# Two ternary feed-forward networks on one core: one power for four variances, the second normalization on ScalarE, longer lags, and turned weights kept from the first call

## The chip, the core and the metric

The kernel runs on one core of a Trainium2 chip. The core has five engines that run side by side, each through its own list of instructions in order: TensorE (PE, matrix products and transposes), VectorE (DVE), ScalarE (ACT), GpSimd (POOL) and SyncE (SP, which here only starts DMAs). They wait for one another by semaphores. The metric is the device time of one execution in microseconds (us), from a median of three runs.

## The reference, cut to what matters

The kernel is a chain of eight layers over 8192 tokens of 128 features. The change touches layers six and eight, which are the same network with the same weights (`x` is 16 x 512 x 128, `W_fc` 512 x 128, `W_proj` 128 x 512, all fp32):

```
def absmean(W):                                  # ternary weights: -1, 0, 1
    gamma = mean(abs(W)) + 1e-6
    return sign(W / gamma) * minimum(round(abs(W / gamma)), 1.0)

def layernorm(x, w, b):
    mu = mean(x, -1); var = mean((x - mu) ** 2, -1)
    return (x - mu) * rsqrt(var + 1e-5) * w + b

def ffn(x):                                      # x: normalized rows
    h = gelu(x @ absmean(W_fc).T)                # exact gelu, 512 wide
    h = layernorm(h, ln_w, ln_b)
    return h @ absmean(W_proj).T

x = x + ffn(_layernorm(x))                       # layer six ("ffn15")
x = x + state_space(_layernorm(x))               # layer seven ("ssm")
x = x + ffn(_layernorm(x))                       # layer eight ("ffn17")
```

## The kernel before

The rows stay in SBUF as 64 tiles of 128 tokens x 128 features (`X`; after layer seven the rows are in another buffer, which the trace calls `ssm_X`). `ternary_ffn` is called twice, with layer seven between, and each call has two parts.

The first part makes the weights. SP loads them; DVE reduces their absolute values (L300), a product with a matrix of ones sums them over the partitions (L376), DVE makes the ternary values (L307, L308), PE turns them (L379, L381), and DVE copies them out of PSUM as `wfcT` and `wpjT`, the latter scaled by `ln_w` (L310 to L314). The product of `ln_b` with the turned weights is `offset` (L385, L316), which is added to every row. The second call does all of it again.

The second part is a pipeline over the 64 tiles, written out in full. Each engine has a list of stages with a lag each, and `in_turn` (L264) walks steps 0, 1, 2, ...: in step s it issues each stage for tile s minus its lag, in the order of the list. The engines wait only for semaphores, so a step is no common clock; it is the order on each engine.

One tile takes this way. DVE: `token_stats` (L320 to L324: statistics, mean and variance, variance + EPS). POOL: `rstd` (L353: that one column to the power -1/2), `norm_x` (L362). PE: `turn_x` (L392, a transpose). ACT: `copy_xT` (L420). PE: `expand` (L397, 512 columns). ACT: `gelu` (L425). DVE: `g_stats` (L329 to L333). POOL: `rstd2` (L357). DVE: `norm_g` (L338). PE: `turn_g` (L403, four transposes). ACT: `copy_gT` (L430). PE: `contract` (L410, four products). DVE: `add` (L345, onto the row). POOL also adds `offset` to the row (`bias_x`, L368). An fp32 product is recorded as two passes, so `expand` is two records and `contract` eight; a transpose is one. Nearly all buffers have two slots (`t % 2`), and a stage that writes slot t waits until the reader of tile t-2 is done.

The orders and lags before are: DVE `add` 6, `norm_g` 4, `g_stats` 3, `token_stats` 0; POOL `rstd2` 3, `bias_x` 2, `rstd` 0, `norm_x` 0; PE `contract` 5, `turn_g` 4, `expand` 2, `turn_x` 1; ACT `copy_gT` 4, `gelu` 2, `copy_xT` 1. In the first call SP also stores three quarters of the rows as they are finished and loads them back in another order for layer seven.

Of the kernel before, what the change touches and what calls it, by code (L numbers as in the profile page):

```python
# [11 lines left out]
P = 128  # L12
# [199 lines left out]
def ternary_ffn(core, name, w_fc, ln_w, ln_b, w_proj, given=None):  # L212
# [4 lines left out]
    WEIGHT_EPS = 1e-6  # L217
    with ExitStack() as ctx:
# [51 lines left out]

        with nc.Block() as block:
            @block.sync
            def _(sp):
                sp.dma_start(wfc[:], w_fc.rearrange("(c p) d -> p c d", p=P)).then_inc(loaded, 16)
                sp.dma_start(wpj[:], w_proj.rearrange("d (c p) -> d c p", p=P)).then_inc(loaded, 16)
                with nc.allow_non_contiguous_dma(reason="small vectors"):
                    sp.dma_start(lnw[:], ln_w.rearrange("(c p) -> p c", p=P)).then_inc(loaded, 16)
                    sp.dma_start(lnb[:], ln_b.rearrange("(c p) -> p c", p=P)).then_inc(loaded, 16)
# [12 lines left out]
            def _(dve):  # L291
                n = [0]

                def done(ins):
                    n[0] += 1
                    ins.then_inc(prep, 1)
                    dve.wait_ge(prep, n[0])
                dve.wait_ge(loaded, 64)
                for k, w in enumerate((wfc, wpj)):
                    done(nc.vector.tensor_reduce(mean_abs[:, k:k + 1], w[:], AX.XY, ALU.add, apply_absolute_value=True))  # L300
                dve.wait_ge(prep_pe, 1)
                done(nc.vector.tensor_scalar(bound[:, 0, :], ps_a[0][:, 0:2], 1.0 / (H * D), WEIGHT_EPS, ALU.mult, ALU.add))
                done(nc.vector.tensor_scalar(bound[:, 1, :], bound[:, 0, :], -0.5, None, ALU.mult))
                done(nc.vector.tensor_scalar(bound[:, 0, :], bound[:, 0, :], 0.5, None, ALU.mult))
                for k, w in enumerate((wfc, wpj)):
                    flat = w[:].rearrange("p c d -> p (c d)")
                    done(nc.vector.tensor_scalar(low[:], flat, bound[:, 1, k:k + 1], None, ALU.is_lt))  # L307
                    done(nc.vector.scalar_tensor_tensor(flat, flat, bound[:, 0, k:k + 1], low[:], ALU.is_gt, ALU.subtract))  # L308
                dve.wait_ge(prep_pe, 2)
                done(nc.vector.tensor_copy(wfcT[:], ps_h[0][:, 0:H]))  # L310
                done(nc.vector.tensor_copy(wpjT_raw[:].rearrange("p c d -> p (c d)"), ps_h[1][:, 0:H]))
                for c in range(HC):
                    done(nc.vector.tensor_scalar(wpjT[:, c, :], wpjT_raw[:, c, :], lnw[:, c:c + 1], None, ALU.mult))  # L313
                    done(nc.vector.tensor_scalar(lnb_wide[:, c, :], core.ones[:], lnb[:, c:c + 1], None, ALU.mult))  # L314
                dve.wait_ge(prep_pe, 3)
                nc.vector.tensor_copy(offset[:], ps_t[0][:, 0:D]).then_inc(offset_done, 1)  # L316

                def token_stats(t, s):
                    wait(dve, x_normed, t - 1)
                    nc.vector.bn_stats(st[:, s, :], X[:, t, :]).then_inc(stats_in, 1)  # L320
                    dve.wait_ge(stats_in, t + 1)
                    nc.vector.bn_aggr(mv[:, s, :], st[:, s, :]).then_inc(var_in, 1)
                    dve.wait_ge(var_in, t + 1)
                    nc.vector.tensor_scalar(ve[:, s:s + 1], mv[:, s, 1:2], EPS, None, ALU.add).then_inc(mean_done, 1)  # L324

                def g_stats(t, s):
                    dve.wait_ge(gelu_done, t + 1)
# [19 lines left out]
                in_turn([(add, 6), (norm_g, 4), (g_stats, 3), (token_stats, 0)])  # L347

            @block.gpsimd
            def _(pool):  # L350
                def rstd(t, s):
                    pool.wait_ge(mean_done, t + 1)
                    nc.gpsimd.tensor_tensor(rs[:, s:s + 1], ve[:, s:s + 1], core.minus_half[:, 0:1], ALU.pow).then_inc(rstd_done, 1)  # L353

                def rstd2(t, s):
                    pool.wait_ge(mean2_done, t + 1)
                    nc.gpsimd.tensor_tensor(rs2[:, s:s + 1], ve2[:, s:s + 1], core.minus_half[:, 0:1], ALU.pow).then_inc(rstd2_done, 1)  # L357
# [12 lines left out]
                pool.wait_ge(offset_done, 1)  # L370
                in_turn([(rstd2, 3), (bias_x, 2), (rstd, 0), (norm_x, 0)])

            @block.tensor
            def _(pe):
                pe.wait_ge(prep, 2)
                nc.tensor.matmul(ps_a[0][:, 0:2], core.ones[:], mean_abs[:], start=True, stop=True).then_inc(prep_pe, 1)  # L376
                pe.wait_ge(prep, 9)
                for c in range(HC):
                    nc.tensor.transpose(ps_h[0][:, c * P:(c + 1) * P], wfc[:, c, :], core.ident[:])  # L379
                for c in range(HC):  # L380
                    last = nc.tensor.transpose(ps_h[1][:, c * P:(c + 1) * P], wpj[:, c, :], core.ident[:])  # L381
                last.then_inc(prep_pe, 1)
                pe.wait_ge(prep, 9 + 2 + 2 * HC)
                for c in range(HC):
                    last = nc.tensor.matmul(ps_t[0][:, 0:D], lnb_wide[:, c, :], wpjT_raw[:, c, :], start=(c == 0), stop=(c == HC - 1))  # L385
                last.then_inc(prep_pe, 1)
                pe.wait_ge(offset_done, 1)
# [25 lines left out]
                in_turn([(contract, 5), (turn_g, 4), (expand, 2), (turn_x, 1)])  # L413

            @block.scalar
            def _(act):
# [15 lines left out]
                in_turn([(copy_gT, 4), (gelu, 2), (copy_xT, 1)])  # L432
# [2251 lines left out]
```

## Time and profile before

| what | us |
|---|---|
| median of 3 runs (lowest, highest) | 4374.76 (4369.3, 4375.27) |
| the profiled execution | 4364.2 |
| its span, first to last instruction | 4362.5 |
| first call: weights, from the first DMA issue to the first statistics | 19.42 |
| first call: pipeline of 64 tiles, to the end of the last `add` | 171.46 |
| second call: weights | 18.01 |
| second call: pipeline | 171.71 |
| from the last `add` to the end (final store) | 12.66 |

The profile is of one execution. A line of the timeline gives the start, the duration, the engine and source line, what is written from what, and in brackets how long the engine had been idle and what released it. The ends of matrix products are modelled: the start of one to the start of the next says more than a duration. The granted clock of TensorE is given as a share of 2.4 GHz; 0.50 is 1.2 GHz.

### The profile page before, as it was taken

To read this page: it belongs to the slowest core of one execution; us is meant where nothing else is said; L and a number is where in the kernel's file an instruction comes from. 1 tells how busy PE (TensorE), PEld (TensorE's weight loads), DVE (VectorE), ACT (ScalarE), POOL (GpSimd) and SP (SyncE) were. 2 spreads that over 40 slices of the span, in tenths; PEclk is the share of its full clock that TensorE was granted. 3 is DMA by queue.
4 is the path that set the end of the run, shared out by engine and by line. 5 is a ranking of instruction groups with operands and counts; after the bars stand their busy time and mean duration, and the time that the engine had idled before them with its cause. 6 is when DMAs were issued, how large, how long until landed. Compare 5 with 4: busy or idle time off the path is not lost. (4 is left out here: it accounts for less than half of the span.)

```text
span 4362.5 us, 89571 instructions
## 1 busy us (share of the span) xinstructions
PE 3701.1 (85%) x31185; PEld 2201.4 (50%) x31185; DVE 2886.9 (66%) x6460; ACT 2161.9 (50%) x5312; POOL 2032.7 (47%) x2121
## 2 busy tenths in 40 slices
PE   6999999955959999999999999985947775977578
PEld 1333333235935555555555555555936664655345
DVE  6888888854556666666666666654556664964577
ACT  2666676742425555555555555543445551544334
POOL 2222222136436666666566566556421112954277
PEclk7999999965979999999999999975979896977779
DMA  5333443212631111111111111112632221110000
GB/s 95 56 59 59 60 59 56 43 45 90 207 99 44 40 45 45 40 43 44 42 41 45 43 40 44 44 54 89 206 86 67 64 63 30 40 41 5 1 6 40
DMA packets 419967, 252.78 MB, mean 58 GB/s; under 512 B 252274, under 2 KB 345954, under 8 KB 418370
## 3 DMA queue, kind: packets, MB, share of 16 engines
q1 hardware_dynamic: 410884, 229.09, 22.9%
q0 software_dynamic: 8640, 17.97, 1.3%
q8 instruction: 255, 4.18, 0.4%
q14 instruction: 188, 1.54, 0.1%
HBM read 75.65 MB, written 41.75 MB: 27 GB/s over the span
## 5 line engine op out<-in xcount | busy, mean ns | idle before, releaser
L2423 POOL TENSOR_TENSOR ra_prob<-ra_prob,ra_inverse 128x256 f32<-128x256 f32 (+3 forms) x512 | 639.7, 1254 | 636.1 <-DVE ra_inverse L2617 486.4
L2579 ACT ACTIVATE ra_prob<-ra_ps_s,ra_low 128x128 f32<-128x128 f32 (+3 forms) x1024 | 533.1, 529 | 741.0 <-DVE ra_low L2591 740.9
L2239 DVE TENSOR_REDUCE ca_mx<-ca_ps_s 128x2 f32<-128x1024 f32 x512 | 600.5, 1210 | 113.1 <-PE ca_ps_s L2100 112.8
L2165 ACT ACTIVATE ca_pT<-ca_ps_p 128x512 f32<-128x512 f32 x1024 | 547.5, 601 | 221.4 <-PE ca_ps_p L2110 219.6
L2591 DVE TENSOR_REDUCE ra_low<-ra_ps_s 128x2 f32<-128x256 f32 (+3 forms) x512 | 408.1, 818 | 310.7 <-PE ra_ps_s L2505 309.6
L2100 PE MATMUL ca_ps_s<-ca_kst,ca_qst 128*128 128x512 bf16 x1024 | 395.9, 393 | 38.2 <-DVE ca_mx L2239 21.1
L2447 PE MATMUL ra_ps_t<-ident,ra_prob 128*128 128x128 f32 x2560 | 364.5, 281 | 44.0 <-ACT ra_probT L2557 36.1
L2110 PE MATMUL ca_ps_p<-ca_qst,ca_kst 128*128 128x512 bf16 x1024 | 386.5, 382 | 4.8 <-ACT ca_pT L2165 3.9
L2505 PE MATMUL ra_ps_s<-ra_kz,ra_qz 64*128 64x128 f32 (+3 forms) x2048 | 381.0, 470 | 0.0
L2447 PEld LDWEIGHTS ra_ps_t<-ident,ra_prob 128*128 128x128 f32 x2560 | 273.4, 141 | 213.2 <-ACT ra_probT L2557 83.2
L2519 PE MATMUL ra_ps_o<-ra_probT,ra_v 128*64 128x512 f32 (+3 forms) x2048 | 331.8, 445 | 0.0
L2416 POOL TENSOR_TENSOR ra_rot<-ra_prod 128x512 f32<-128x512 f32 x256 | 320.4, 1273 | 11.9 <-DVE ra_prod L2608 11.9
L2459 PE MATMUL ra_ps_r<-ra_xT,ra_w 128*128 128x512 f32 x512 | 280.6, 630 | 7.4 <-DVE ra_prod L2608 5.9
L2120 PE MATMUL ca_ps_o<-ca_pT,ca_vst 128*32 128x512 f32 x2048 | 272.8, 605 | 0.1
L2607 DVE TENSOR_TENSOR ra_prod<-ra_ps_r,ra_cos 128x512 f32<-128x512 f32 x256 | 176.3, 689 | 144.0 <-PE ra_ps_r L2459 140.2
L2519 PEld LDWEIGHTS ra_ps_o<-ra_probT,ra_v 128*64 128x64 f32 x2048 | 124.2, 136 | 270.2 <-issue 261.6
L2110 PEld LDWEIGHTS ca_ps_p<-ca_qst,ca_kst 128*128 128x128 bf16 x1024 | 98.3, 97 | 292.8 <-ACT ca_pT L2165 198.8
L2599 DVE COPY ra_probT<-ra_ps_t 128x512 f32<-128x512 f32 x320 | 217.3, 679 | 19.0 <-PE ra_ps_t L2447 19.0
L592 POOL DMA_INDIRECT moe_back<-moe_ysb,moe_hs x142 | 136.0, 958 | 161.7 <-DVE moe_ysb L873 156.0
L2579 ACT ACTIVATION_READ_ACCUMULATOR ra_prob<-ra_ps_s,ra_low 128x1 f32 x1024 | 207.9, 203 | 0.0
L866 DVE TENSOR_TENSOR moe_act<-moe_bank,moe_b1T 128x512 f32<-128x512 f32 x142 | 98.2, 692 | 149.1 <-PE moe_bank L686 141.9
L2557 ACT COPY ra_probT<-ra_ps_t 128x512 f32<-128x512 f32 x320 | 188.4, 589 | 4.0 <-PE ra_ps_t L2447 4.0
(411 smaller groups left out, 7333.8 us busy)
## 6 DMA issues: line engine op xcount, KB each, us to landing
moe_w_own<-moe_w1T SPq DMA_DIRECT2D x142, 256.0 KB
ra_qz<-ra_rot SPq DMA_DIRECT2D x512, 64.0 KB, 2.0
ra_kz<-ra_rot SPq DMA_DIRECT2D x512, 64.0 KB, 2.0
ca_kst<-ca_bounce SPq DMA_DIRECT2D x256, 64.0 KB
ca_bounce<-ca_thirds SPq DMA_DIRECT2D x192, 64.0 KB, 3.0
ca_qst<-ca_bounce SPq DMA_DIRECT2D x64, 192.0 KB
moe_hs<-moe_rows SPq DMA_DIRECT2D x142, 66.0 KB, 2.1
moe_raw<-in_L_ffn_W SPq DMA_DIRECT2D x32, 256.0 KB, 2.9
```

What stands on the lines that cost most here:

```text
L2100: ins = nc.tensor.matmul(out[:, k % 2 * 512:(k % 2 + 1) * 512], chunk(qst, P, h, a, qt), chunk(kst, P, h, a), start=True, stop=True)
L2110: nc.tensor.matmul(out[:], chunk(kst, P, h, a, kt), chunk(qst, P, h, a), start=True, stop=True).then_inc(sg["filled"], 1)
L2165: nc.scalar.activation(pT[:, (NS * hp + u) % PRING, :], ps_p[n % NP][:], ACT.Exp).then_inc(sg["drained"], 1)
L2239: nc.vector.tensor_reduce(mx[:, hm % 2, 2 * j:2 * j + 2], ps_s[m % 2][:].rearrange("p (b k) -> p b k", b=2), AX.X, ALU.max)\
L2416: nc.gpsimd.tensor_tensor(rot[:, front % 2, o, x, :], prod[:, o, 2 * x, :], prod[:, o, 2 * x + 1, :], op).then_inc(sg["rotated"], 1)
L2423: nc.gpsimd.tensor_tensor(at, at, inverse[:, n % PROB, 2 * tile:2 * tile + 2].unsqueeze(2).broadcast_to([P, 2, keys]), ALU.mult)\
L2447: last = nc.tensor.transpose(ps_t[f % 2][:, k * P:(k + 1) * P], prob[:, n % PROB, c, head, kt * P:(kt + 1) * P], core.ident[:])
L2459: nc.tensor.matmul(ps_r[:], w[:, j // 2, j % 2, k % NQ, :], xT[:, b % 2, :], start=True, stop=True).then_inc(sg["qk_in"], 1)
L2505: last = nc.tensor.matmul(part(n, tile)[:, head, :], qz[half, n % RING, tile * P:keys], kz[half, n % RING, 0:keys], start=False, stop=True ...
L2519: last = nc.tensor.matmul(ps_o[head * DH:(head + 1) * DH, kt * P:], v[:, n // 2 % VRING, kt, d:d + DH], probT[:, i, first:first + S - kt * P],
L2579: nc.scalar.activation(prob[:, score % PROB, t, head, 0:keys], part(score, t)[:, head, :], ACT.Exp, bias=low[:, score % PROB, at:at + 1], ...
L2591: nc.vector.tensor_reduce(low[:, n % PROB, 2 * tile:2 * tile + 2], part(n, tile), AX.X, ALU.min).then_inc(sg["low_done"], 1)
```

## The change

It has four parts.

1. The turned weights and `offset` are kept in three tiles that live outside the call (`TernaryWeights`). The second call loads nothing and skips the whole first part.
2. DVE writes mean and variance of two row tiles and of two tiles of activations, six tiles behind them, into one buffer (`mv[:, r, 0:4, :]`). One `variances(k)` adds EPS to the four columns, and one `rstd(k)` on POOL raises 128 x 4 values to -1/2, where there were four powers of 128 x 1.
3. `norm_g` moves from DVE to ACT, as an activation with function Identity, scale `rs` and bias `shift`, both one value per partition. `shift` (minus mean times `rs`) is a new DVE instruction for two tiles, `shifts(k)`.
4. The lags grow from 6 to 11, `g` has six slots in place of two, the statistics four, and the orders change. PE: `turn_g` 9, `contract` 10, `expand` 4, `turn_x` 3. ACT: `norm_g` 9, `gelu` 5, `copy_xT` 4, `copy_gT` 9. DVE: `add` 11, `g_stats` 6, `token_stats` 0, then in even steps 2k+2 `shifts(k)`, in odd steps 2k+1 `variances(k)`. POOL: `norm_x` 2, `bias_x` 3, then in odd steps 2k+1 `rstd(k)`. For a row tile t the pair k is t // 2, for an activation tile (t + 6) // 2.

```diff
-def ternary_ffn(core, name, w_fc, ln_w, ln_b, w_proj, given=None):
+def ternary_ffn(core, name, w_fc, ln_w, ln_b, w_proj, kept, given=None):
...
+    ready, wfcT, wpjT, offset = kept.ready, kept.wfcT, kept.wpjT, kept.offset
+    XS, GS = 4, 6
...
+        NORM_X, TURN_X, EXPAND, GELU, STATS_G, NORM_G, CONTRACT, ADD = 2, 3, 4, 5, 6, 9, 10, 11
+        PAIRS = (T + STATS_G) // 2
+        def pair_of(t):
+            return t // 2, t // 2 % 2, t % 2
+        def pair_of_g(t):
+            return (t + STATS_G) // 2, (t + STATS_G) // 2 % 2, 2 + t % 2
...
+                if not ready:
+                    weights()
...
                 def token_stats(t, s):
-                    wait(dve, x_normed, t - 1)
-                    nc.vector.bn_stats(st[:, s, :], X[:, t, :]).then_inc(stats_in, 1)
+                    k, r, x = pair_of(t)
+                    wait(dve, x_normed, t - XS + 1)
+                    nc.vector.bn_stats(st[:, t % XS, :], X[:, t, :]).then_inc(stats_in, 1)
                     dve.wait_ge(stats_in, t + 1)
-                    nc.vector.bn_aggr(mv[:, s, :], st[:, s, :]).then_inc(var_in, 1)
-                    dve.wait_ge(var_in, t + 1)
-                    nc.vector.tensor_scalar(ve[:, s:s + 1], mv[:, s, 1:2], EPS, None, ALU.add).then_inc(mean_done, 1)
+                    wait(dve, rstd_done, k - 1)
+                    nc.vector.bn_aggr(mv[:, r, x, :], st[:, t % XS, :]).then_inc(mean_in, 1)
...
-                def norm_g(t, s):
-                    dve.wait_ge(rstd2_done, t + 1)
-                    wait(dve, g_turned, t - 1)
-                    nc.vector.tensor_scalar(gn[:, s, :], g[:, s, :], mv2[:, s, 0:1], rs2[:, s:s + 1],
-                                            ALU.subtract, ALU.mult).then_inc(g_normed, 1)
+                def variances(k):
+                    r = k % 2
+                    wait(dve, mean_in, min(2 * k + 2, T))
+                    wait(dve, mean2_in, 2 * k + 2 - STATS_G)
+                    wait(dve, rstd_done, k - 1)
+                    nc.vector.tensor_scalar(ve[:, r, :], mv[:, r, :, 1], EPS, None, ALU.add).then_inc(var_done, 1)
+                def shifts(k):
+                    r = k % 2
+                    dve.wait_ge(rstd_done, k + 1)
+                    wait(dve, g_normed, 2 * k - 2 - STATS_G)
+                    nc.vector.scalar_tensor_tensor(shift[:, r, :], mv[:, r, 2:4, 0], -1.0, rs[:, r, 2:4], ALU.mult, ALU.mult).then_inc(shift_done, 1)
...
+                nc.vector.memset(mv[:], 0.0).then_inc(mv_zeroed, 1)
...
+                def rstd(k):
+                    pool.wait_ge(var_done, k + 1)
+                    wait(pool, x_normed, min(2 * k - 2, T))
+                    wait(pool, g_normed, 2 * k - 2 - STATS_G)
+                    wait(pool, shift_done, k - 1)
+                    nc.gpsimd.tensor_tensor(rs[:, k % 2, :], ve[:, k % 2, :], core.minus_half[:, 0:4], ALU.pow).then_inc(rstd_done, 1)
...
-                in_turn([(contract, 5), (turn_g, 4), (expand, 2), (turn_x, 1)])
+                in_turn([(turn_g, NORM_G), (contract, CONTRACT), (expand, EXPAND), (turn_x, TURN_X)])
...
                 def gelu(t, s):
                     act.wait_ge(hidden, t + 1)
-                    wait(act, g_normed, t - 1)
-                    nc.scalar.activation(g[:, s, :], ps_h[s][:, 0:H], ACT.Gelu).then_inc(gelu_done, 1)
+                    wait(act, g_normed, t - GS + 1)
+                    wait(act, stats2_in, t - GS + 1)
+                    nc.scalar.activation(g[:, t % GS, :], ps_h[s][:, 0:H], ACT.Gelu).then_inc(gelu_done, 1)
+                def norm_g(t, s):
+                    k, r, x = pair_of_g(t)
+                    act.wait_ge(shift_done, k + 1)
+                    wait(act, g_turned, t - 1)
+                    nc.scalar.activation(gn[:, s, :], g[:, t % GS, :], ACT.Identity, bias=shift[:, r, x - 2:x - 1], scale=rs[:, r, x:x + 1]).then_inc(g_normed, 1)
...
-                in_turn([(copy_gT, 4), (gelu, 2), (copy_xT, 1)])
+                in_turn([(norm_g, NORM_G), (gelu, GELU), (copy_xT, EXPAND), (copy_gT, NORM_G)])
+    kept.ready = True
+class TernaryWeights:
+    def __init__(self, nc, ctx):
+        sb = lambda n, s: ctx.enter_context(nc.sbuf_tensor(f"ternary_{n}", s, F32))
+        self.ready = False
+        self.wfcT, self.wpjT, self.offset = sb("wfcT", [P, 512]), sb("wpjT", [P, 4, D]), sb("offset", [P, D])
```

## Rows read from the trace of the kernel before

**Rows 1.** Windows: length; busy and count of PE, PEld, DVE, ACT, POOL; clock; DMA.
```profile
3684.53:3855.99 171.46, 165.86 (x960) 112.25 (x960) 151.49 (x513) 87.09 (x193) 155.78 (x256) 0.97 0.13 38
4160.12:4178.13 18.01, 4.63 (x18) 3.85 (x18) 8.23 (x21) 0.00 (x0) 0.00 (x0) 0.50 0.12 30
4178.13:4349.84 171.71, 166.22 (x960) 112.56 (x960) 151.11 (x513) 87.11 (x193) 155.42 (x256) 0.97 0.01 1
```

**Rows 2.** Timeline of one steady tile of the second call: POOL, and PE's one wait.
```profile
4252.24 0.56 POOL L357 TENSOR_TENSOR ffn_rs<-ffn_ve,minus_half 128x1 f32<-128x1 f32 x1
...
4252.77 0.46 POOL L368 TENSOR_TENSOR ssm_X<-ssm_X,ffn_offset 128x128 f32<-128x128 f32 x1
...
4253.18 0.73 POOL L353 TENSOR_TENSOR ffn_rs<-ffn_ve,minus_half 128x1 f32<-128x1 f32 x1
...
4253.56 0.42 PEld L403 LDWEIGHTS ffn_ps_t<-ident,ffn_gn 128*128 128x128 f32 x4 [0.19 <-DVE ffn_gn L338]
...
4254.01 0.80 POOL L362 TENSOR_SCALAR ffn_xn<-ssm_X,ffn_mv,ffn_rs 128x128 f32<-128x128 f32 x1
...
4254.78 0.56 POOL L357 TENSOR_TENSOR ffn_rs<-ffn_ve,minus_half 128x1 f32<-128x1 f32 x1
```

**Rows 3.** Timeline, PE, a tile late in the second call.
```profile
4328.70 0.27 PE L392 MATMUL ffn_ps_a<-ident,ffn_xn 128*128 128x128 f32 x1
...
4328.81 1.06 PE L410 MATMUL ffn_ps_y<-ffn_wpjT,ffn_gT 128*128 128x128 f32 x8
...
4329.71 0.66 PE L403 MATMUL ffn_ps_t<-ident,ffn_gn 128*128 128x128 f32 x4
...
4330.20 1.02 PE L397 MATMUL ffn_ps_h<-ffn_wfcT,ffn_xnT 128*128 128x512 f32 x2
...
4331.06 0.28 PE L392 MATMUL ffn_ps_a<-ident,ffn_xn 128*128 128x128 f32 x1
```

**Rows 4.** All ACT instructions of some forms: busy us, mean ns.
```profile
L425 ACT ACTIVATE ffn_g<-ffn_ps_h 128x512 f32<-128x512 f32 x128 | 76.5, 597 | 41.4 <-PE ffn_ps_h L397 40.2 <-DVE ffn_gn L338 1.1
L430 ACT COPY ffn_gT<-ffn_ps_t 128x512 f32<-128x512 f32 x128 | 74.9, 585 | 118.7 <-PE ffn_ps_t L403 118.7
...
L420 ACT COPY ffn_xnT<-ffn_ps_a 128x128 f32<-128x128 f32 x128 | 33.4, 261 | 53.2 <-PE ffn_ps_a L392 53.2
L1031 ACT ACTIVATE ssm_xn<-ssm_X,ssm_nb,ssm_rs 128x128 f32<-128x128 f32 x64 | 26.4, 487 | 6.7 <-DVE ssm_nb L1153 6.7
...
L425 ACT ACT_TABLE_LOAD x2 | 2.6, 1283 | 0.0
```

**Rows 5.** Single lines of the code: duration in ns, least, median, most; starts.
```profile
L1385 POOL TENSOR_TENSOR ssm_yrs<-ssm_yvar,minus_half x16: 1007/1378/1380, 4096.1 to 4152.4; 128x4 f32<-128x4 f32 x16
...
L1402 DVE SCALAR_TENSOR_TENSOR ssm_ynb<-ssm_ymv,ssm_yrs x16: 161/1215/1218, 4097.1 to 4153.9; 128x4 f32<-128x4 f32 x16
...
L1196 DVE TENSOR_SCALAR ssm_var<-ssm_mv x16: 169/170/1645, 3862.3 to 3960.7; 128x4 f32<-128x4 f32 x16
```

**Rows 6.** Timeline, DVE statistics in the second call, and the first call's last addition.
```profile
4253.43 0.68 DVE L329 BATCH_NORM_STATS2 ffn_st<-ffn_g 128x6 f32<-128x512 f32 x1
...
4254.14 0.18 DVE L331 BATCH_NORM_AGGREGATE ffn_mv<-ffn_st 128x2 f32<-128x6 f32 x1
...
4254.43 0.28 DVE L320 BATCH_NORM_STATS2 ffn_st<-ssm_X 128x6 f32<-128x128 f32 x1
...
3855.70 0.29 DVE L345 TENSOR_TENSOR X<-ffn_ps_y,X 128x128 f32<-128x128 f32 x1 [1.98 <-PE ffn_ps_y L410]
```

**Rows 7.** Timeline, POOL in the layer between, two products ahead of which L1402 waited.
```profile
4153.79 2.48 POOL L1389 TENSOR_TENSOR ssm_ys<-ssm_yn,ssm_gam 128x512 f32<-128x512 f32 x2
```

**Rows 8.** Timeline, PE's first products in the first call.
```profile
3687.77 2.07 PE L397 MATMUL ffn_ps_h<-ffn_wfcT,ffn_xnT 128*128 128x512 f32 x2 [0.35 <-ACT ffn_xnT L420]
...
3693.92 1.37 PE L397 MATMUL ffn_ps_h<-ffn_wfcT,ffn_xnT 128*128 128x512 f32 x2
...
3695.23 1.06 PE L410 MATMUL ffn_ps_y<-ffn_wpjT,ffn_gT 128*128 128x128 f32 x8
```

More of the change, by code:

```diff
@@ L291, in _ @@
             def _(dve):
[L292 to L315, printed above, removed]
@@ L330, in g_stats @@
                     dve.wait_ge(stats2_in, t + 1)
-                    nc.vector.bn_aggr(mv2[:, s, :], st2[:, s, :]).then_inc(var2_in, 1)
-                    dve.wait_ge(var2_in, t + 1)
-                    nc.vector.tensor_scalar(ve2[:, s:s + 1], mv2[:, s, 1:2], EPS, None, ALU.add).then_inc(mean2_done, 1)
-                def norm_g(t, s):
-                    dve.wait_ge(rstd2_done, t + 1)
-                    wait(dve, g_turned, t - 1)
-                    nc.vector.tensor_scalar(gn[:, s, :], g[:, s, :], mv2[:, s, 0:1], rs2[:, s:s + 1],
-                                            ALU.subtract, ALU.mult).then_inc(g_normed, 1)
+                    wait(dve, shift_done, k - 1)
@@ L345, in add @@
                     nc.vector.tensor_tensor(xt, ps_y[s][:, 0:D], xt, ALU.add).then_inc(added, 1)
-                in_turn([(add, 6), (norm_g, 4), (g_stats, 3), (token_stats, 0)])
+                nc.vector.memset(mv[:], 0.0).then_inc(mv_zeroed, 1)
+                dve.wait_ge(mv_zeroed, 1)
+                for step in range(T + ADD):
+                    if 0 <= step - ADD < T:
+                        add(step - ADD, (step - ADD) % 2)
+                    if 0 <= step - STATS_G < T:
+                        g_stats(step - STATS_G, step % 2)
+                    if step < T:
+                        token_stats(step, step % 2)
+                    if step % 2 == 0 and 1 <= step // 2 <= PAIRS:
+                        shifts(step // 2 - 1)
+                    if step % 2 == 1 and step // 2 < PAIRS:
+                        variances(step // 2)
             @block.gpsimd
             def _(pool):
[L351 to L357, printed above, removed]
+                def rstd(k):
[4 more added lines that the diff above has]
+                    nc.gpsimd.tensor_tensor(rs[:, k % 2, :], ve[:, k % 2, :], core.minus_half[:, 0:4], ALU.pow).then_inc(rstd_done, 1)
                 def norm_x(t, s):
-                    pool.wait_ge(rstd_done, t + 1)
+                    k, r, x = pair_of(t)
+                    pool.wait_ge(rstd_done, k + 1)
                     wait(pool, x_turned, t - 1)
-                    nc.gpsimd.tensor_scalar(xn[:, s, :], X[:, t, :], mv[:, s, 0:1], rs[:, s:s + 1],
+                    nc.gpsimd.tensor_scalar(xn[:, s, :], X[:, t, :], mv[:, r, x, 0:1], rs[:, r, x:x + 1],
                                             ALU.subtract, ALU.mult).then_inc(x_normed, 1)
@@ L368, in bias_x @@
                     nc.gpsimd.tensor_tensor(xt, xt, offset[:], ALU.add).then_inc(x_biased, 1)
-                pool.wait_ge(offset_done, 1)
-                in_turn([(rstd2, 3), (bias_x, 2), (rstd, 0), (norm_x, 0)])
+                if not ready:
+                    pool.wait_ge(offset_done, 1)
+                for step in range(2 * PAIRS + 1):
+                    if 0 <= step - NORM_X < T:
+                        norm_x(step - NORM_X, step % 2)
+                    if 0 <= step - NORM_X - 1 < T:
+                        bias_x(step - NORM_X - 1, step % 2)
+                    if step % 2 == 1 and step // 2 < PAIRS:
+                        rstd(step // 2)
@@ L373, in _ @@
             @block.tensor
             def _(pe):
[L375 to L387, printed above, removed]
+                def weights():
+                    pe.wait_ge(prep, 2)
+                    nc.tensor.matmul(ps_a[0][:, 0:2], core.ones[:], mean_abs[:], start=True, stop=True).then_inc(prep_pe, 1)
+                    pe.wait_ge(prep, 9)
+                    for c in range(HC):
+                        nc.tensor.transpose(ps_h[0][:, c * P:(c + 1) * P], wfc[:, c, :], core.ident[:])
+                    for c in range(HC):
+                        last = nc.tensor.transpose(ps_h[1][:, c * P:(c + 1) * P], wpj[:, c, :], core.ident[:])
+                    last.then_inc(prep_pe, 1)
+                    pe.wait_ge(prep, 9 + 2 + 2 * HC)
+                    for c in range(HC):
+                        last = nc.tensor.matmul(ps_t[0][:, 0:D], lnb_wide[:, c, :], wpjT_raw[:, c, :], start=(c == 0), stop=(c == HC - 1))
+                    last.then_inc(prep_pe, 1)
+                    pe.wait_ge(offset_done, 1)
@@ L389, in turn_x @@
+                if not ready:
+                    weights()
                 def turn_x(t, s):
```

77 lines of the change are left out of this document (50 added, 27 removed).

## The prediction, made before the changed kernel ran

> **What bounds the kernel now.** I read the time by windows first, then the timeline of single tiles, then single lines for the prices. The windows [rows 1] give the size of what can move: two pipelines of 171.5 and 171.7 us, and 18.0 us in which the second call makes its weights anew, with PE at 0.50 of its clock and ACT and POOL idle. All else lies outside the change.
>
> In a steady tile [rows 2] the same POOL instruction comes back after 4254.78 - 4252.24 = 2.54 us, and POOL's four instructions take 0.56 + 0.46 + 0.73 + 0.80 = 2.55: POOL is full. PE comes next. In the tile of [rows 3] no input was late: `contract` starts 0.11 after `turn_x`, `turn_g` 0.90 later, `expand` 0.49 later, the next `turn_x` 0.86 later: 2.36 together. The ordinary tile is longer by the 0.19 for which PE's weight load waits on `norm_g` [rows 2]. So relief of POOL is worth 0.18 us a tile and then PE ends it, if nothing else comes first.
>
> At this point the profile can be read in another way: PE's busy time is 165.9 of 171.5 us [rows 1], which would leave nothing to win. The Trainium skill (Trainium Kernel Development and Optimization, Performance Expectations) calls matmul busy time a bad metric, because matmuls are pipelined; by it there is room, by the bare share there is none. The start times in [rows 3] decide for room, and that the share is right stays a rival below.
>
> **The change part by part.** I write P for the time of a steady tile and work against the profiled execution (4364.2 us, 10.6 below the median of 4374.8); the difference is then taken off the median.
>
> *Kept weights.* The second call begins with its tile work where the first DMA was issued: -18.0 us [rows 1]. Nothing was beside this stretch, so all of it counts. The first call changes by one small memset, below 0.2.
>
> *POOL.* Four powers become one of 128x4 for two tiles. Its row reads 1.01 at least and 1.38 at most [rows 5]; I take 1.01, since `norm_g` leaves DVE and DVE has few instructions left that stretch POOL's. Two tiles cost 1.01 + 2 x (0.80 + 0.46) = 3.53, or 1.77 a tile (1.95 at the other end): no longer the bound.
>
> *ACT.* `norm_g` has no row of its shape. The Identity with scale and bias of 128x128 takes 0.487; a copy grows from 0.261 to 0.585 when its width grows fourfold [rows 4], so 0.487 + 0.32 = 0.81. Ends: 0.60 (gelu, same width, no operand per partition) and 0.487 x 0.585 / 0.261 = 1.09. ACT has 0.81 + 0.60 + 0.26 + 0.59 = 2.26 a tile, below 2.36, and 2.54 at the upper end, which would cancel the gain. ACT's order works out: `copy_xT` and gelu cover the time PE needs for `turn_g`, and `norm_g` of the next tile is done before PE has finished `expand` and `turn_x`.
>
> *DVE.* It loses 0.6 to 0.7 of `norm_g` and both 128x1 additions of EPS, and gains for two tiles `variances` (0.17; one case of 1.65) and `shifts` (0.16 alone, median 1.22) [rows 5]. A step is `add` 0.29, statistics 0.71 to the next start, aggregate 0.18, statistics 0.28, aggregate 0.18 [rows 6]: at most 1.64. Two steps with 0.17 and at most 1.22 are 4.7, which is just 2 x 2.36, and 3.6 with the short `shifts`.
>
> *The new loop.* What counts of DVE is one path: `contract` in PE's step 2k+1 (start S), `add` first in DVE's step 2k+2, the statistics, `shifts(k)`, then `norm_g` in ACT's step 2k+3 and `turn_g`. `shifts` is queued behind `add`, and the next `add` behind `shifts`. At P = 2.36 PE wants the second next `turn_g` at S + 0.90 + 0.86 + 0.11 + 2.36 = S + 4.23, so `norm_g` (0.81, and 0.06 of semaphore on either side, the step from the end of one instruction to the next that waits) must start by S + 3.30. DVE arrives at `shifts` at S + 1.10 + 1.64 = S + 2.74.
>
> There it meets POOL. The `shifts` of the layer between took 1.215 at the median [rows 5], while POOL ran two products of 1.24 [rows 7]: it ended with the first. So it waits for the end of the POOL instruction under way. POOL starts `rstd(k)` when `variances(k)` is done, one step earlier, at S - 2.36 + 2.74 + 0.04 + 0.17 + 0.08 = S + 0.67; the power ends at 1.68, `norm_x(2k)` at 2.48, `bias_x` at 2.94, `norm_x(2k+1)` at 3.74. DVE arrives at 2.74, inside `bias_x`; `shifts` ends at 2.94 + 0.16 = 3.10, 0.20 ahead of need. So PE keeps 2.36. The margin by which DVE catches `bias_x` and not the `norm_x` behind it is 0.20 too, or 0.10 if POOL's instructions overlap by 0.03 as those of [rows 2] do.
>
> *Longer lags.* The start is dearer. Before, the first `contract` ended at 3695.23 + 1.06 - 3684.53 = 11.8 us after the first statistics [rows 1, 8]. After, from DVE's first instruction: two tiles of statistics, then the power 1.4 to 2.4, `norm_x` 3.2, turn and copy 4.0, `expand` at half clock to 6.1 (2.07, [rows 8]), then one tile per 2.07 + 0.05 + 0.60 + 0.26 less 0.1 of overlap = 2.9 until the clock rises, some 6.5 us after the first `expand` began, as it did before (between the 2.07 and the 1.02 of [rows 3] lies the 1.37 at 3693.92). `expand` of tiles 0, 1, 2 ends at 6.1, 9.0, 11.4. `norm_x` of tile 5 needs the turn of tile 3, at 11.7, and `rstd(3)`, which holds the first activation variances, is queued behind it and a `bias_x`: 13.0 to 14.0. `shifts(3)` then waits for one `norm_x`: 14.9. `norm_g(0)` 15.8, `turn_g` 16.5, `copy_gT` 17.2, then `norm_g(1)` and `turn_g(1)`, which stand ahead of `contract(0)`: 18.4. It ends at 19.5, 7.7 later than before. I hold this to 3 us either way.
>
> Then 57 tiles at P. After the last `expand` six tiles remain without it; ACT leads them, each 0.81 + 0.66 (`turn_g`, [rows 3]) + 0.09 of semaphores + 0.59 less 0.1 of overlap = 2.05, and with the last `contract` and `add` the end comes 11.7 after `contract(57)`. A call takes 19.5 + 57 P + 11.7 = 31.2 + 57 P; at 2.36 that is 165.7 for 171.5.
>
> *Sum.* Saved: 18.0 + 2 x (171.5 - 31.2 - 57 P) = 298.6 - 114 P. At P = 2.36: 29.6, of which 18.0 are the weights and 11.6 the two pipelines. 4374.8 - 29.6 = 4345.2; of the profiled execution 4334.6.
>
> **The rivals.**
> - *`shifts` misses `bias_x`.* If DVE arrives 0.1 to 0.2 later against POOL, it waits for `norm_x(2k+1)`. Then `shifts` ends at S - P + 6.10 + 0.16, `norm_g`, `turn_g` and `contract` follow, and 2P = 6.26 - P + 0.93 + 0.49 gives P = 2.56, with the overlaps of both engines about 2.52: 11.3 saved, 4363.5. For it: the small margin. Against it: `shifts` still has 0.20 to spare where it hits.
> - *PE or ACT is full at 2.54* (the busy share is right, or `norm_g` takes 1.09): the pipelines only lose on their lags; 298.6 - 289.6 = 9.0, 4365.8. Against it: the tile of 2.36.
> - *`shifts` loses to every POOL instruction in the queue* until POOL waits for the next variances. It then ends 0.46 later than in the first rival, but POOL's work starts earlier against a longer P: 3P = 7.68 + 0.46, less the overlaps, P = 2.63, 1.2 lost, 4376.0, no change. Against it: the 1.215 for one product of two [rows 5, 7].
> - *Slower: the function tables.* Identity now alternates with Gelu, twice a tile. If Identity isn't in the table that Gelu needs, every change costs a load of 1.283 [rows 4]: ACT has 2.26 + 2.57 = 4.8 a tile, P = 4.8, 248.6 lost, 4623.4. It decides as soon as ACT passes P = 2.62 (298.6 / 114), which one load per tile does. For it: no row shows Identity beside Gelu. Against it: two loads serve all 128 gelus beside 256 copies [rows 4]. The Trainium skill (ScalarE: Activation LUTs, Table sets: the hidden batching unit) says that cheap functions, identity among them, are in every set; by that there is no load, and no run here shows it yet.
>
> **How the numbers follow.** Forecast 0.52, `shifts` late 0.20, full at 2.54 0.11, losing to all 0.05, tables 0.03; 0.09 stays for what I haven't named, half of it better than the forecast. Differences under 0.2% (8.7 us) can't be told from no change here. Faster (below 4366.0): the forecast, nearly all of the first rival, half of the second, the better half of the unnamed: 0.77. Within 0.2%: 0.14. Slower: 0.09. The forecast alone spans 4337 to 4353 (start 3 us either way in each call, P from 2.34 to 2.40). The range of 8 in 10 reaches over the first two rivals: 4336 to 4367.
>
> **What would show it.** Right: no weight instructions in the second call, and about 18 us between the old and new first statistics; steady tiles of 2.36 with PE's weight loads without waits; `norm_g` near 0.81 and no table load beyond two; powers near 1.01, POOL idle about a quarter; the first `contract` 19 to 20 us after the start. Wrong: PE waiting for `norm_g` in every second tile with `shifts` of 0.7 to 0.95 ahead of it (first rival); PE at 2.54 with no waits at all; a table load in every tile; or a first `contract` well after 23 us, which would eat the pipelines' gain.

## The result, and the profile after

The changed kernel takes 4338.27 us (median of 4 runs, 4331.4 to 4343.58), the kernel before 4372.03 beside it: ratio 0.9922, 95% interval 0.9905 to 0.9939. Forecast were 4345.2, a range of 4336 to 4367 and a gain of 29.6 us; the two medians differ by 33.8. The profiled executions differ by less (4364.2 to 4343.58), because in the one of after the unchanged layers ahead of the first call came out 10.6 us longer. From the first statistics to the last addition, where alone the change works, it is 4349.84 - 3684.53 = 665.3 before [rows 1] and 634.1 after: 31.2 less.

The two pipelines of after, from the first instruction of their loop (`memset`) to the last addition, a stretch of the steady state, and last the same stretch of the kernel before (columns as in [rows 1]):

```profile
3695.11:3860.41 165.30, 156.64 (x960) 116.14 (x960) 102.19 (x392) 126.76 (x257) 112.50 (x163) 0.94 0.13 39
4164.61:4329.23 164.62, 156.03 (x960) 115.84 (x960) 101.97 (x391) 126.78 (x257) 112.46 (x163) 0.94 0.00 1
...
4240.00:4280.00 40.00, 40.00 (x264) 31.00 (x263) 27.16 (x106) 33.83 (x71) 29.39 (x44) 1.00 0.01 2
...
4240.00:4280.00 40.00, 39.95 (x239) 27.31 (x237) 37.22 (x126) 21.07 (x48) 38.33 (x64) 1.00 0.01 2
```

Against [rows 1] the pipelines are 6.2 and 7.1 us shorter, and between them lie 304.2 us for 322.1: the 18 us of the weights are gone. POOL is busy for 29.39 of 40 us, before for 38.33, and PE for all 40. The tile that PE sets, by its timeline:

```profile
4251.66 0.60 PE L446 MATMUL ffn_ps_t<-ident,ffn_gn 128*128 128x128 f32 x4
4252.10 1.06 PE L453 MATMUL ffn_ps_y<-ternary_wpjT,ffn_gT 128*128 128x128 f32 x8
4252.99 1.02 PE L440 MATMUL ffn_ps_h<-ternary_wfcT,ffn_xnT 128*128 128x512 f32 x2
4253.85 0.27 PE L435 MATMUL ffn_ps_a<-ident,ffn_xn 128*128 128x128 f32 x1
4253.96 0.60 PE L446 MATMUL ffn_ps_t<-ident,ffn_gn 128*128 128x128 f32 x4
```

From `turn_g` to `turn_g` it is 4253.96 - 4251.66 = 2.30 us, and none of these rows waits. Against [rows 3] one step is shorter: `turn_g` to `contract` takes 0.44; there `turn_g` to `expand` took 0.49.

The weight loads of `turn_g` still show an idle time that is put down to `norm_g`. Here is one, and below it the same load in the run with `norm_g` on VectorE (further down):

```profile
4253.86 0.47 PEld L446 LDWEIGHTS ffn_ps_t<-ident,ffn_gn 128*128 128x128 f32 x4 [0.29 <-ACT ffn_gn L475]
...
4253.53 0.47 PEld L446 LDWEIGHTS ffn_ps_t<-ident,ffn_gn 128*128 128x128 f32 x4 [0.29 <-issue]
```

In that run `norm_g` had ended 0.95 ahead of the load, yet the load idles the same 0.29 and the tile is the same 2.30. So the idle time of the load is not a late input.

The single lines that the change made or grew (duration in ns, least, median, most; then the loads of ScalarE's tables, busy us and mean ns):

```profile
L475 ACT ACTIVATE ffn_gn<-ffn_g,ffn_shift,ffn_rs x128: 814/835/837, 3710.8 to 4325.6; 128x512 f32<-128x512 f32 x128
...
L359 DVE SCALAR_TENSOR_TENSOR ffn_shift<-ffn_mv,ffn_rs x70: 142/155/415, 3697.5 to 4322.3; 128x2 f32<-128x2 f32 x70
...
L388 POOL TENSOR_TENSOR ffn_rs<-ffn_ve,minus_half x70: 1006/1023/1037, 3696.5 to 4321.2; 128x4 f32<-128x4 f32 x70
...
L469 ACT ACT_TABLE_LOAD x2 | 2.6, 1283 | 0.0
```

Still two table loads for 128 gelus and now 128 `norm_g` between them, so the rival of the tables is out. The Trainium skill (ScalarE: Activation LUTs, Table sets: the hidden batching unit) has identity in every set of tables. The trace agrees, with its two loads.

`shifts` and the POOL instruction beside it, in a steady tile and at the end of the second call:

```profile
4254.31 0.80 POOL L394 TENSOR_SCALAR ffn_xn<-ssm_X,ffn_mv,ffn_rs 128x128 f32<-128x128 f32 x1
...
4254.61 0.15 DVE L359 SCALAR_TENSOR_TENSOR ffn_shift<-ffn_mv,ffn_rs 128x2 f32<-128x2 f32 x1
```
```profile
4313.99 0.45 POOL L400 TENSOR_TENSOR ssm_X<-ssm_X,ternary_offset 128x128 f32<-128x128 f32 x1
4314.04 0.41 DVE L359 SCALAR_TENSOR_TENSOR ffn_shift<-ffn_mv,ffn_rs 128x2 f32<-128x2 f32 x1
```

In the middle of `norm_x` it takes 0.15; beside `bias_x` it ends with it. Of the 70 `shifts`, 52 start inside a `norm_x` and take 0.15 to 0.16; the two that start inside a `bias_x` take 0.41.

The start of the second call, PE, and its windows (columns as above; the clock stands ahead of the last two):

```profile
4168.70 2.07 PE L440 MATMUL ffn_ps_h<-ternary_wfcT,ffn_xnT 128*128 128x512 f32 x2 [0.35 <-ACT ffn_xnT L463]
...
4180.38 2.08 PE L440 MATMUL ffn_ps_h<-ternary_wfcT,ffn_xnT 128*128 128x512 f32 x2 [0.63 <-ACT ffn_xnT L463]
...
4182.46 1.06 PE L446 MATMUL ffn_ps_t<-ident,ffn_gn 128*128 128x128 f32 x4
4183.31 1.38 PE L440 MATMUL ffn_ps_h<-ternary_wfcT,ffn_xnT 128*128 128x512 f32 x2
...
4185.40 1.06 PE L453 MATMUL ffn_ps_y<-ternary_wpjT,ffn_gT 128*128 128x128 f32 x8
```
```profile
4164.60:4179.60 15.00, 9.48 (x13) 3.11 (x13) 7.77 (x33) 3.84 (x9) 10.82 (x15) 0.50 0.00 0
4179.60:4189.60 10.00, 9.26 (x42) 5.89 (x42) 5.21 (x18) 7.38 (x15) 6.63 (x10) 0.79 0.01 2
```

Five `expand`s (4168.70 to 4180.38, 2.92 apart) run at half clock, each after an idle 0.35 or 0.63; the sixth is the mixed one (1.38, between the lengths at the two clocks), after the first `turn_g` has run in what was such a gap. Before, the mixed one came 6.2 us after the first `expand` [rows 8], here 14.6. The first `contract` ends 21.85 us after the `memset` (4185.40 + 1.06 - 4164.61), in the first call 22.5; before it was 11.8.

### The profile page after: what moved, and what is told of

The parts are those of the page before. It is cut to its first block and busy times, and to the rows that moved or that the text cites. A ratio compares the mean times of both kernels' runs of the same rounds, so it can differ in the third digit from the quotient of the medians.

```text
span 4341.9 us, 89574 instructions
## 1 busy us (share of the span) xinstructions
PE 3676.8 (85%) x31167; PEld 2202.5 (51%) x31167; DVE 2777.1 (64%) x6198; ACT 2242.0 (52%) x5440; POOL 1946.3 (45%) x1935
## 3 DMA queue, kind: packets, MB, share of 16 engines
q1 hardware_dynamic: 409156, 228.56, 22.6%
## 5 line engine op out<-in xcount | busy, mean ns | idle before, releaser
L2160 PE MATMUL ca_ps_s<-ca_kst,ca_qst 128*128 128x512 bf16 x1024 | 394.2, 391 | 38.1 <-DVE ca_mx L2299 22.5
L2160 PEld LDWEIGHTS ca_ps_s<-ca_kst,ca_qst 128*128 128x128 bf16 x1024 | 98.6, 98 | 179.6 <-DVE ca_mx L2299 93.2
```

The source lines that it names most:

```text
L2160: ins = nc.tensor.matmul(out[:, k % 2 * 512:(k % 2 + 1) * 512], chunk(qst, P, h, a, qt), chunk(kst, P, h, a), start=True, stop=True)
```

## The experiments

Each kernel is the changed one with one edit, unless its text says otherwise. The total moves in layers that no edit touches (one kernel below took 4339.71 in a single run on one chip and 4320.65 in the profiled run on another, with the same pipelines to 0.1 us), so pipelines are compared by their own length, from the `memset` to the last addition: 165.3 and 164.6 in the changed kernel, 164.8 and 164.6 in a second trace of it.

**The weights made again.**
```diff
-    kept.ready = True
```


> The second call makes its weights again; all else is as in the changed kernel. Theory (the kept weights are worth their whole stretch, since nothing lay beside it): the time from the end of the layer between to the second call's first row statistics grows by 18.0 us and the second pipeline stays at 164.6 us. Rival (the weight work also readied something for the pipeline, TensorE's clock above all): the second pipeline gets shorter, because TensorE has just run; then under 18 us come back in all.

The window from the first DMA issue to the second `memset`:
```profile
4163.90:4182.00 18.10, 4.63 (x18) 3.85 (x18) 8.24 (x20) 0.00 (x0) 0.00 (x0) 0.50 0.13 29
```
18.1 us are back, with the same 18 PE instructions as in [rows 1]. The pipelines take 164.8 and 165.7 us: the second is 1.1 longer than in the changed kernel, not shorter as the rival had it. The weights are worth 18 us, and the work on them readied nothing for the pipeline behind it.

**Four powers instead of one.**
```diff
-nc.gpsimd.tensor_tensor(rs[:, k % 2, :], ve[:, k % 2, :], core.minus_half[:, 0:4], ALU.pow).then_inc(rstd_done, 1)
+for c in range(4):
+    nc.gpsimd.tensor_tensor(rs[:, k % 2, c:c + 1], ve[:, k % 2, c:c + 1], core.minus_half[:, 0:1], ALU.pow).then_inc(rstd_done, 1)
```
(the waits on `rstd_done` count by four.)


> The one power of 128x4 becomes four of 128x1 again, at the same place in POOL's order; all else is as in the changed kernel. Theory (POOL was the bound before, and what took it off was partly that norm_g left DVE, so that a power takes 0.56 and not 0.73): POOL has 4 x 0.56 + 2 x (0.80 + 0.46) = 4.76 for two tiles, 2.30 to 2.38 a tile, against TensorE's 2.30: a steady tile of 2.30 to 2.38, 0 to 9 us for both calls, and a start of the pipeline about 3 us later in each. Rival (joining the powers is what pays): the steady tile goes back towards 2.5, over 20 us for both calls.

169.3 and 169.3 us: 4.0 and 4.7 more, of which 2.8 lie between the first and the last addition and the rest in the start. Its steady window:
```profile
4240.00:4280.00 40.00, 40.00 (x258) 29.95 (x258) 27.14 (x102) 34.33 (x69) 38.37 (x70) 1.00 0.01 2
```
POOL has grown from 29.39 to 38.37. PE shows 40.00 of 40 again, yet its `contract`s start at 4192.26, 4194.56, 4196.86, 4199.16 and 4201.64: every fourth tile is 2.48 instead of 2.30, 2.345 on average. A full PE share stands here beside a tile of 2.30 as beside one of 2.345, as did 39.95 of the same 40 us beside 2.54 before (the window in the section on the result). The starts of its instructions tell them apart.

**`norm_g` back on VectorE.**
```diff
-    in_turn([(norm_g, NORM_G), (gelu, GELU), (copy_xT, EXPAND), (copy_gT, NORM_G)])
+    in_turn([(gelu, GELU), (copy_xT, EXPAND), (copy_gT, NORM_G)])
...
+                    if 0 <= step - NORM_G < T:
+                        norm_g(step - NORM_G, (step - NORM_G) % 2)   # first in VectorE's step; `shifts` is gone
```


> norm_g goes back to VectorE (first in its order, lag 9), shifts fall away, ScalarE has only gelu and the two copies; lags, joined powers and kept weights stay. Theory (VectorE has 1.53 a tile without norm_g, and norm_g costs 0.6 to 0.67 and stretches POOL's powers): VectorE about 2.2 to 2.3 a tile, beside TensorE's 2.30: a steady tile of 2.30 to 2.40, 0 to 11 us for both calls, powers of 128x4 at 1.0 to 1.4. Rival (the move to ScalarE is what pays): a steady tile of 2.5 or more, over 20 us for both calls. If it is faster than the changed kernel, the tail is the cause: without norm_g ScalarE leads the last tiles with less than 2.05.

162.6 and 162.3 us, 2.7 and 2.3 us **less** than the changed kernel. The gain lies mostly at the end: from the first addition to the last it is 140.5 us for 142.4, and this 1.9 lies in the last tiles; the start is 0.8 and 0.4 shorter. `turn_g` of the last tiles, first of this kernel, then of the changed one:
```profile
4314.47 0.66 PE L446 MATMUL ffn_ps_t<-ident,ffn_gn 128*128 128x128 f32 x4 [0.62 <-DVE ffn_gn L359]
...
4315.92 0.66 PE L446 MATMUL ffn_ps_t<-ident,ffn_gn 128*128 128x128 f32 x4
...
4317.31 0.60 PE L446 MATMUL ffn_ps_t<-ident,ffn_gn 128*128 128x128 f32 x4
```
```profile
4320.29 0.66 PE L446 MATMUL ffn_ps_t<-ident,ffn_gn 128*128 128x128 f32 x4 [0.54 <-ACT ffn_gn L475]
...
4322.34 0.65 PE L446 MATMUL ffn_ps_t<-ident,ffn_gn 128*128 128x128 f32 x4 [0.49 <-ACT ffn_gn L475]
...
4324.38 0.66 PE L446 MATMUL ffn_ps_t<-ident,ffn_gn 128*128 128x128 f32 x4 [0.49 <-ACT ffn_gn L475]
```
Without `expand` to hide behind, `norm_g` and `copy_gT` on the same engine make 2.04 a tile; on two engines it is 1.4. With the powers joined, moving `norm_g` to ScalarE costs 2.5 us a call.

**The longer lags alone.** The last two edits together: four powers and `norm_g` on VectorE; the lags and the kept weights stay.


> Of the change only the longer lags and the kept weights (and the one addition of EPS for four variances): the powers are four of 128x1 again and `norm_g` is on VectorE again. Theory: the lags alone, which take the waits on the round trip away, give most of what the pipelines gained: GpSimd has 2.11 / 2 + 0.80 + 0.46 = 2.31 us a tile, as much as TensorE's 2.30, so each pipeline takes 163 to 168 us. Rival: GpSimd must be relieved for any gain (it was full in the kernel before): 170 to 172 us.

177.9 and 177.7 us: 6.4 and 6.0 **more** than the kernel before [rows 1]. My theory missed, and by more than the rival allowed. The steady window, and POOL with what VectorE ran beside it:
```profile
4240.00:4280.00 40.00, 38.29 (x241) 27.90 (x240) 30.84 (x104) 20.67 (x48) 39.16 (x64) 1.00 0.01 1
```
```profile
4260.52 0.55 DVE L359 TENSOR_SCALAR ffn_gn<-ffn_g,ffn_mv,ffn_rs 128x512 f32<-128x512 f32 x1 [1.00 <-POOL ffn_rs L389]
4260.58 1.06 POOL L395 TENSOR_SCALAR ffn_xn<-ssm_X,ffn_mv,ffn_rs 128x128 f32<-128x128 f32 x1
...
4261.62 0.45 POOL L401 TENSOR_TENSOR ssm_X<-ssm_X,ternary_offset 128x128 f32<-128x128 f32 x1
...
4262.06 0.79 POOL L395 TENSOR_SCALAR ffn_xn<-ssm_X,ffn_mv,ffn_rs 128x128 f32<-128x128 f32 x1
...
4262.82 0.63 POOL L401 TENSOR_TENSOR ssm_X<-ssm_X,ternary_offset 128x128 f32<-128x128 f32 x1
...
4263.41 2.10 POOL L389 TENSOR_TENSOR ffn_rs<-ffn_ve,minus_half 128x1 f32<-128x1 f32 x4
```
POOL is full, as before. I had left out that `norm_g` on VectorE stretches POOL's instructions beside it (`norm_x` 1.06 for 0.79, `bias_x` 0.63 for 0.45): POOL's rows of two tiles add up to 2.10 + 1.06 + 0.45 + 0.79 + 0.63 = 5.03, and two tiles take 5.03 (4266.64 - 4261.61, every second `contract`), hardly less than the 2 x 2.54 of [rows 2]. The lags' dearer start (the first addition after 24 us, before after 13.1 and 13.6) then has too little to set against it.

So there are four kernels with the longer lags, told apart by two edits (both pipelines, us; before: 343.2):

| | four powers | one power |
|---|---|---|
| `norm_g` on VectorE | 355.6 | 324.9 |
| `norm_g` on ScalarE | 338.6 | 329.9 |

Either edit alone relieves POOL: joining the powers gains 30.7 us, moving `norm_g` 17.0. The two don't add up, because PE's 2.30 ends the tile after either or nearly so.

**Shorter lags.**
```diff
-NORM_X, TURN_X, EXPAND, GELU, STATS_G, NORM_G, CONTRACT, ADD = 2, 3, 4, 5, 6, 9, 10, 11
+NORM_X, TURN_X, EXPAND, GELU, STATS_G, NORM_G, CONTRACT, ADD = 2, 2, 3, 4, 4, 7, 8, 9
```


> The changed kernel with shorter lags (`turn_x` 2, `expand` 3, gelu 4, statistics of g 4, `norm_g` 7, `contract` 8, `add` 9 for 3, 4, 5, 6, 9, 10, 11). Theory: the lags of the change are what keeps the round trip through four engines off the path: with statistics of g in the same step as gelu, `contract` -> `expand` -> gelu -> statistics -> `shifts` -> `norm_g` -> `turn_g` closes, the steady tile rises from 2.30 to 2.5 or more, TensorE waits for `norm_g`, and each pipeline takes over 170 us although the start is 3 to 5 us shorter. Rival: there is slack enough, the tile stays at 2.30 and each pipeline gains 2 to 5 us: 160 to 163.

183.7 and 183.9 us, 12 more than before the change. Its waits from 4230 to 4330 us (engine, line, releaser; us in total, times, longest):
```profile
DVE ffn_st L343 <- ACT ffn_g L469: 37.5, 37, 1.1
...
PEld ffn_ps_t L446 <- ACT ffn_gn L475: 26.0, 38, 1.1
ACT ffn_gn L475 <- DVE ffn_shift L359: 15.0, 19, 0.8
```
The round trip closes as expected: statistics wait for gelu, `norm_g` for `shifts`, PE for `norm_g`; from the first addition to the last it is 2.60 a tile on average. With lags this short, the change loses more than the joined power gains; lags between these and the longer ones weren't tried.

**`shifts` beside `bias_x`, and with four columns.** First, `shifts` ahead of the token's statistics and POOL's `bias_x` ahead of its `norm_x`:


> VectorE issues shifts between the statistics of the activations and those of the rows, and POOL runs bias_x ahead of norm_x, so that shifts meets a POOL instruction with two SBUF tensors (bias_x, 128x128) where it now meets one with one tensor (norm_x), beside which it took 0.155. Theory A (the wait depends on POOL's instruction: two tensors block, one does not): shifts takes 0.3 to 0.6 in steady tiles and the steady tile stays 2.30. Theory B (an instruction of two columns does not wait at all): shifts stays at 0.16. The times of the two kernels should agree within 4 us in the pipelines by both.

165.2 and 164.6 us. In the steady tile `shifts` started as `bias_x` ended (4252.21 and 4252.22), so nothing can be read there; where they started together, in the ramp, it is plain:
```profile
4168.10 0.46 POOL L400 TENSOR_TENSOR ssm_X<-ssm_X,ternary_offset 128x128 f32<-128x128 f32 x1
...
4168.16 0.41 DVE L359 SCALAR_TENSOR_TENSOR ffn_shift<-ffn_mv,ffn_rs 128x2 f32<-128x2 f32 x1 [1.79 <-POOL ffn_rs L388]
```
The 0.41 end with `bias_x`, 0.01 later. Ten `shifts` of this kernel start beside a `bias_x`, and each ends with it. Then the width:
```diff
-nc.vector.scalar_tensor_tensor(shift[:, r, :], mv[:, r, 2:4, 0], -1.0, rs[:, r, 2:4], ALU.mult, ALU.mult)
+nc.vector.scalar_tensor_tensor(shift[:, r, :], mv[:, r, :, 0], -1.0, rs[:, r, :], ALU.mult, ALU.mult)
```


> In the changed kernel `shifts` is 128x2 and took 0.15 us although GpSimd was in the middle of `norm_x` (0.80); the layer between has one of 128x4 that took 1.215 beside a product of two tensors. Here `shifts` is 128x4 (all four means and deviations; two of the four results are not used), all else as in the changed kernel. Theory A: what counts is what GpSimd runs (one tensor and two columns per partition in `norm_x`, two tensors in the layer between), not the width: `shifts` stays below 0.2 us in the steady state and the time stays within 4 us of the changed kernel's. Theory B: the width counts: `shifts` takes 0.5 to 0.9 us in most pairs, and the steady tile may rise above 2.30.

```profile
4252.06 0.80 POOL L395 TENSOR_SCALAR ffn_xn<-ssm_X,ffn_mv,ffn_rs 128x128 f32<-128x128 f32 x1
...
4252.36 0.16 DVE L360 SCALAR_TENSOR_TENSOR ffn_shift<-ffn_mv,ffn_rs 128x4 f32<-128x4 f32 x1
```
0.16 in the middle of `norm_x`, four columns wide, and pipelines of 165.3 and 164.6. Not the width but the POOL instruction decides.

**TensorE kept at work in the ramp.**
```diff
+def fill(n):
+    for c in range(n):
+        nc.tensor.transpose(ps_y[1][:, 0:P], core.ident[:], core.ident[:])
+fill(14)                       # ahead of the loop; and fill(4) after turn_x(t) for t < 7
```


> Adds work without use: 14 transposes of the identity on TensorE ahead of each pipeline, and 4 after each `turn_x` of the first 7 tiles. Theory: the first `expand`s take 2.07 us because TensorE had gaps ahead of them; with the gaps filled the clock rises early, `expand` takes 1.06 or less from one of the first tiles on, and the first `add` starts 3 to 4 us earlier than 21.9 to 22.6 us after the pipeline's start: 6 to 8 us less in all. Rival 1: the ramp is set by the chain through GpSimd's powers and the long lags, whatever the clock: the first `add` stays within 1 us, the total within 2 us. Rival 2: the fills themselves, at 0.1 to 0.2 us each, stand in the way of `expand` and `turn_x` and the ramp gets longer by 1 to 3 us.

The second call's first `expand`s:
```profile
4166.30 1.71 PE L440 MATMUL ffn_ps_h<-ternary_wfcT,ffn_xnT 128*128 128x512 f32 x2
...
4168.85 1.13 PE L440 MATMUL ffn_ps_h<-ternary_wfcT,ffn_xnT 128*128 128x512 f32 x2 [0.30 <-ACT ffn_xnT L473]
...
4170.82 1.13 PE L440 MATMUL ffn_ps_h<-ternary_wfcT,ffn_xnT 128*128 128x512 f32 x2 [0.30 <-ACT ffn_xnT L473]
```
The second `expand` already runs at the full clock (granted 1.00 from 4168.85 to 4172.00, where the changed kernel has 0.50) and tiles come 1.97 apart instead of 2.92. The first addition starts after 17.3 and 17.9 us (22.6 and 21.9), the pipelines take 160.0 and 160.7: 9.2 us less in all, a little more than expected. The low clock was what made the ramp longer than I had it.

**Both gains together, and what was timed.** `norm_g` on VectorE and the fills, first one run:


> `norm_g` back on VectorE without `shifts`, as in the run before that was 2.3 to 2.7 us faster per pipeline, together with the added transposes on TensorE at the start of each pipeline. If both gains are independent (one at the tail, one at the start), each pipeline is 162.5 less 3 to 4: 158.5 to 159.5 us. If the fills bring nothing: 162 to 163. If they lengthen the start: over 163.

157.8 and 158.5 us, near the 157.3 and 158.3 that the sum of both gains asks. Then timed, beside the changed kernel and the kernel before with only the weights kept:


> The version of the run with `norm_g` on VectorE and the added transposes at the start, now timed. Theory: its two pipelines of 157.8 and 158.5 us against 171.5 and 171.7, and 18.0 us of weights, make 44.9 us less than the kernel before: ratio 0.990 less another 0.003, 0.9895 to 0.9900, and 13 to 14 us below the changed kernel timed beside it. Rival: the gain of the stages is given back elsewhere: within 5 us of the changed kernel.

> The changed kernel as it is, for comparison on the same chip: 0.992 to 0.993 of the kernel before (31.2 us less by the stages).

> The kernel before with nothing but the kept weights. Theory: 18.0 us less, ratio 0.9959, and both pipelines stay at 171.5 to 171.7. Rival: the second pipeline starts with a cold TensorE either way, but without the weights' products ahead of it its clock rises later, and 1 to 3 us of the 18 are lost there.

| on one chip | us, median | to before (95%) |
|---|---|---|
| before | 4374.37 | |
| kept weights alone | 4352.06 | 0.9956 (0.9942 to 0.9970) |
| the changed kernel | 4339.69 | 0.9922 (0.9909 to 0.9936) |
| `norm_g` on VectorE and fills | 4323.12 (4 runs) | 0.9894 (0.9878 to 0.9909) |

The pipelines of the last version, when timed:
```profile
3687.00:3844.80 157.80, 154.94 (x1002) 119.23 (x1002) 130.14 (x421) 81.57 (x193) 120.55 (x163) 0.99 0.14 41
4147.80:4306.30 158.50, 156.29 (x1002) 120.26 (x1002) 130.29 (x420) 81.54 (x193) 120.60 (x163) 0.98 0.01 1
```
The weights alone are worth 22.3 us by the medians, 19.2 by the ratio (0.44% of 4374.37; its interval, 13 to 25, holds the 18.0); the old pipelines stay at 171.8 and 172.3. The last version beats both kernels (its longest run, 4332.46, lies below the changed kernel's shortest, 4336.0); its pipelines are 44.9 us below before with the weights' 18.0, inside the ratio's interval of 40 to 53. PE has 64 x 2.30 = 147 of its 158 us to do.

## Why the prediction was right

- **Kept weights:** 18.0 forecast, 18.1 back when undone. The 17.9 measured between the calls agree so closely by luck: with the weights kept, the time between the pipelines lies anywhere from 300.7 to 304.6 us in the traces.
- **POOL was the bound:** joining its powers, or taking away `norm_g`, which stretches it, opens the tile; the lags alone open nothing. The one power took 1.02 for 1.01.
- **P, 2.36 forecast, 2.30 measured.** I summed starts in [rows 3], a tile whose `turn_g` row, 0.66 for 0.60 when its input is early, hid a late input: `norm_g` of that tile ended at 4329.65, 0.06 ahead of `turn_g`. The new order on PE isn't the cause, since the three `turn_g` rows of 0.60 ahead of an `expand` in the kernel before also have 0.44 to it. In the sum that is 57 x 0.06 = 3.4 us a call too much.
- **The start, 19.5 forecast, 22.5 and 21.85 measured:** 3.0 and 2.35 too short, at the edge of the 3 us I gave it, and the mis-sized step is the clock. I let it rise 6.5 us after the first `expand`, as in the kernel before, where `turn_g` and `contract` came in early; with lags of 9 and 10 they come 14 us in. The fills gave 5.3 and 4.0 us back. This cancels most of the gain in P: a call was forecast at 165.7 and took 165.3 and 164.6. That the sum came out so close is luck, two terms wrong by some 3 us in opposite directions.
- **`norm_g` on ScalarE:** 0.81 forecast, 0.835 at the median; ScalarE has 33.8 of 40 us, not the bound. The tail of 2.05 a tile came out at 2.04. What I didn't ask is what this move adds once POOL is relieved: by the two-by-two table it costs 5.0 us.
- **`shifts` waits out a POOL instruction: wrong in the steady tile.** At 4254.61 it didn't wait for `norm_x`. So the margin of 0.20, on which the first and third rivals rested, wasn't a margin: with `norm_x` in its way `shifts` loses nothing. Right only beside `bias_x`.
- **POOL's place against `contract` was wrong too.** I let POOL start the power 0.67 after `contract` (S). It starts 4253.19 - 4252.10 = 1.09 after, because `norm_x`, ahead of it in POOL's order, first waits for PE's transpose:
```profile
4252.01 0.80 POOL L394 TENSOR_SCALAR ffn_xn<-ssm_X,ffn_mv,ffn_rs 128x128 f32<-128x128 f32 x1 [1.07 <-PE ffn_ps_a L435]
...
4253.19 1.02 POOL L388 TENSOR_TENSOR ffn_rs<-ffn_ve,minus_half 128x4 f32<-128x4 f32 x1
```
  So `shifts`, at S + 2.51 for 2.74, met `norm_x` and not `bias_x`. It cost nothing, but not for the reason given in the forecast.
- **The sign "weight loads without waits" didn't come**, though the tile did: the loads idle 0.29 in every steady tile, and that idle time costs nothing (the section on the result).
- **PE full by its share** fell with the tile of 2.30 at a share that had been 39.95 of 40 before too.

## What to carry to other kernels

TensorE's busy share said nothing here about the room left; sum the starts of a tile in which nothing is late, and mind that a longer first row can hide a late input. Where a loop gets longer lags, price its start with the clock in mind: TensorE's first tiles run alone with gaps between them, and here 14 transposes ahead of the loop and 4 after each of the first seven `turn_x`, without any use for their results, gave 9 us back. Of a change with several edits to one bound, ask what each adds when the others stand.

## What the runs showed of the hardware

- A `scalar_tensor_tensor` of two SBUF operands on VectorE wasn't held to the end of GpSimd's `tensor_scalar` (0.15 and 0.16 within a row of 0.80; at most 0.24 in the run with shorter lags), but was by its `tensor_tensor` (0.41, to the end of a row of 0.46; 1.215 in [rows 5]). The Trainium skill (SBUF — State Buffer, Who interferes with whom) has a VectorE instruction with two SBUF inputs contend with a GpSimd instruction that reads SBUF. `norm_x` reads SBUF and didn't hold `shifts` up, so here the measurement decides; the runs have only these two kinds, and why they differ stays open.
- The other way round, VectorE's `norm_g` lengthened `norm_x` from 0.79 to 1.06 where it started 0.06 ahead of it, and `bias_x` from 0.45 to 0.63 where it ran into its start.
- The granted clock was 0.50 (1.2 GHz) over the second call's first 15 us, in which `expand` took 2.07 with an idle 0.35 or 0.63 ahead of each, and rose after the gaps were filled: by `turn_g` in the changed kernel, and by the added transposes in the other, where it was 1.00 (2.4 GHz) from 4168.85 on.
